# Product bank let go by a VectorE copy to SBUF, with the division of its 4x64 columns on GpSimd, in a causal attention and ternary feed-forward kernel

## The chip, the cores and the metric

The kernel runs on all 8 cores of one Trainium2 chip. Each core works on 2 of the 16 sequences and writes its own part of the output; the cores exchange nothing. The metric is the time of one execution on the device in microseconds, taken from the slowest core.

## The reference, cut to what matters

One transformer layer on x of shape (16, 2048, 1024), with a layer norm without weights ahead of either half:

```python
x = x + attn(layernorm(x)); x = x + ffn(layernorm(x))
# attn: 16 heads, 64 plain + 32 rotary columns for q and k, keys and values from a latent of 256
scores = einsum('bhqd,bhkd->bhqk', q, k) / sqrt(96)      # causal mask
m = max(scores, -1); exp_scores = exp(scores - m)
denom = sum(exp_scores, -1); C = exp(lobo_log)[head]
y = einsum('bhqk,bhkd->bhqd', exp_scores / (denom + C), v)
return y.reshape(b, t, 1024) @ Wo
# ffn: weights rounded to -1, 0, 1 by their mean, activations rounded to 8 bits per row,
#      silu(gate) * up, then down
```

The quantity touched here is `y`: the kernel forms the product of the unnormalised exponentials with `[v, 1]`, so that column 64 of every product is the denominator, and divides afterwards.

## The kernel before

A core runs five stages one after the other: prologue of sequence 0 (`stage_prologue(0)`), attention of sequence 0 (`stage_attention(0)`), the same two for sequence 1, then the feed-forward part over 32 tiles of 128 rows. Between stages every engine waits for the others, and the SyncE queue waits for its stores.

An attention stage is one software pipeline written out by hand in steps. `NMAIN` is 640: 8 pairs of heads times 80 row tiles of scores. Each engine runs its own loop `for x in range(NSTEP)` over the same steps in program order and takes those pieces of work whose step has come; semaphores tie the engines together. A unit is one head and one block of 512 queries, `(p, Q, hd)`; a pair has 8 units, a stage 64, the kernel 128. In what follows units are numbered from 0, eight to a pair, and the step of a unit is counted within a pair of 80 steps. The last products of units 0 to 5 fall on steps 34, 38, 46, 54, 66 and 78 of their pair and those of units 6 and 7 on steps 14 and 30 of the next (`unit_done`).

In a step the engines do the following.

- TensorE: `row_scores` (scores of 128 queries against up to 512 keys, for their maxima only; three PSUM banks, so the tile of step x+4 needs the maximum of step x+1), `key_scores` (the scores again, transposed), a piece of the next pair's query projection (`project`), `transposed_maxima`, and `product`, which accumulates the products of a unit in one PSUM bank, columns 3584 to 3843. There is only one such bank. The first products of the next unit fall three steps after the last products of the one before, and wait for `o_sb`, the semaphore that tells that the bank has been read out (line 880).
- VectorE: `maximum` (line 927, one reduction of a bank), every 10 steps or so `q_times_table` (line 224), and at a unit's last step `normalize` (lines 936 to 961): denominators plus C (947), reciprocal (953), and the product of the 4x64 columns with the reciprocals into `oS` in bf16 (957). In the first sequence it also takes the statistics of sequence 1 (967, 973, 981, 982).
- ScalarE: `exponential` (1019), key evictions, and per weight piece an absolute sum in sequence 0 (1051) or the rounding to fp8 in sequence 1 (1058). The latter waits for GpSimd's `wr` of the same piece (1139), three steps behind it.
- GpSimd: `split` of the maxima into three bf16 parts (1081 to 1088), needed by `transposed_maxima` six steps later; `q_evict` (234, 237, 239); one weight cast per pair at step 40 (1124; in sequence 1 for the first six pairs only); `next_hidden` (1095) and the `wo` cast (1133) in sequence 0; the scaling of a weight piece (1139) in sequence 1, at steps 1, 8, 14, 21, 28, 34, 41, 48, 54, 61, 68 and 74. `q_evict` falls on steps 11, 19, 31, 39, 51, 59, 71 and 79.
- SyncE queue: loads of weight pieces two pieces ahead (735), the store of `oS` to `a_scr` two steps after a unit's last products (792, 793), stores of the rounded weights (802, 803), and in the last steps the loads for the feed-forward part (669, 676).

Of the kernel before, what the change touches and what calls it, by code (L numbers as in the profile page):

```python
# [10 lines left out]
F32 = mybir.dt.float32  # L11
# [4 lines left out]
ALU = mybir.AluOpType  # L16
# [38 lines left out]
def build_program():  # L55
# [39 lines left out]
    def sem(name):  # L95
        return ctx.enter_context(nc.semaphore(name))
# [519 lines left out]
    for x in range(NSTEP):  # L616
        if x in keys_at:
            slot_of_key[keys_at[x]] = len(slot_of_max) + len(slot_of_key)
        if x in maxima_at:
# [8 lines left out]
    m_nm, m_split = sem("m_negmax"), sem("m_split")  # L628
    slot_full, slot_free = sem("slot_full"), sem("slot_free")
    p_done = sem("p_done")  # L630
    o_den, o_rec, o_sb, o_out = (sem("o_den"), sem("o_rec"), sem("o_sb"),
                                 sems("o_out", 2))
    w_in, w_abs = sems("w_in", 4), sem("w_abs")
# [49 lines left out]
    def stage_attention(s):  # L683
# [5 lines left out]
        msp = [sb("msp%d_%d" % (s, b), [128, 512], BF16, sc)  # L689
               for b in range(2)]  # L690
        oS = [sb("oS%d_%d" % (s, b), [128, 256], BF16, sc) for b in range(2)]
        den = [sb("den%d_%d" % (s, b), [128, 8], F32, sc) for b in range(2)]
        wr = [sb("wr%d_%d" % (s, b), [128, 1024], F32, sc) for b in range(4)]
        if s == 1:
# [32 lines left out]
        with nc.Block() as blk:  # L727
            @blk.sync
            def _(sync):
                def load_weights(c):  # L730
                    if s == 0:
                        need(sync, w_abs, c - 3)
                    else:
                        need(sync, t_q, c - 3)
                    sync.dma_start(
                        out=wr[c % 4][:], in_=weight_piece(c)).then_inc(
                            (w_in if s == 0 else t_in)[c % 4], 16)

                for c in range(2):
                    load_weights(c)  # L740
                for x in range(NSTEP):
                    if x in piece_at and piece_at[x] + 2 < 96:
                        load_weights(piece_at[x] + 2)
                    if s == 1 and x in ffn_load:
                        load_ffn_weights(sync, ffn_load[x])
                    p, pos = divmod(x, 80)
                    if pos == 20 and p < (NPAIR if s == 0 else NPAIR - 2):
                        P = NPAIR * s + p + 2
                        sync.wait_ge(wq_bf, P)
                        load_wq(sync, P)  # L750
                    if s == 0 and x < NMAIN and x % 40 == 10:
                        w = x // 40
                        need(sync, a_wo, w)
                        sync.dma_start(
                            out=wo32[:],
                            in_=d["wo"][128 * p:128 * p + 128,
                                        512 * (w % 2):512 * (w % 2 + 1)]
                        ).then_inc(a_wo_in, 16)
                    if s == 0 and x < NMAIN and x % 40 == 30:
                        w = x // 40  # L760
                        sync.wait_ge(a_wo, w + 1)
                        sync.dma_start(out=wo_scr[:, 512 * w:512 * (w + 1)],
                                       in_=wob[:]).then_inc(a_wo_out, 16)
                    if s == 0 and x in next_load:
                        i = next_load[x]
                        need(sync, n_h, i - 3)
                        sync.dma_start(
                            out=xb[i % 4][:],
                            in_=d["x"][1, 128 * i:128 * i + 128, :]).then_inc(
                                n_x_in[i % 4], 16)  # L770
                    if s == 0 and x in next_store:
                        i = next_store[x]
                        sync.wait_ge(n_h, i + 1)
                        sync.dma_start(out=h_scr[128 * i:128 * i + 128, :],
                                       in_=hb[i % 2][:]).then_inc(
                                           n_out[i % 2], 16)
                    if s == 0 and x in next_transpose:
                        i = next_transpose[x]
                        if i == 0:

                            sync.wait_ge(q_ps, 8 * NPAIR)
                            for b in range(2):
                                sync.wait_ge(n_out[b], 16 * 8)
                        sync.dma_start_transpose(
                            out=hT3[:, :, 128 * i:128 * i + 128],
                            in_=h_scr[128 * i:128 * i + 128, :]).then_inc(
                                n_hT[i // 4], 16)
                    if x - 2 in unit_done:
                        p, Q, hd = unit_done[x - 2]
                        U = 8 * (NPAIR * s + p) + 2 * Q + hd  # L790
                        a = 64 * (2 * p + hd)
                        sync.wait_ge(o_sb, U + 1)
                        sync.dma_start(
                            out=a_scr[s, 4 * Q:4 * Q + 4, :,
                                      a:a + 64].rearrange("i q e -> q i e"),
                            in_=oS[U % 2][:].rearrange(
                                "q (i e) -> q i e", i=4)).then_inc(
                                    o_out[U % 2], 16)
                    if s == 1 and x - 5 in piece_at:
                        c = piece_at[x - 5]  # L800
                        wi, a = divmod(c, 32)
                        sync.wait_ge(t_q, c + 1)
                        sync.dma_start(
                            out=w8_scr[wi, :, 1024 * a:1024 * (a + 1)],
                            in_=w8[c % 3][:]).then_inc(t_out[c % 3], 16)
                for b in range(2):
                    sync.wait_ge(o_out[b], 16 * 4 * NPAIR * (s + 1))
                if s == 0:
                    sync.wait_ge(a_wo_out, 16 * 16)
                else:  # L810
                    for b in range(3):
                        sync.wait_ge(t_out[b], 16 * 32)

            @blk.tensor
            def _(tensor):
# [59 lines left out]
                def product(p, Q, hd, j):  # L875
# [1 line left out]
                        tensor.wait_ge(slot_free, NSLOT * s + 1  # L877
                                       + slot_of_key[(p, Q, hd, j)])
                    if j == 0:
                        need(tensor, o_sb, 8 * (NPAIR * s + p) + 2 * Q + hd)  # L880
                    for t in range(max(0, j - 4 * Q), 4):
                        mm = tensor.matmul(  # L882
                            out=S[:, 3584 + 65 * t:3584 + 65 * t + 65],
# [33 lines left out]
            def _(vector):  # L917
# [20 lines left out]
                def normalize(p, Q, hd):  # L938

                    U = 8 * (NPAIR * s + p) + 2 * Q + hd  # L940
                    h = 2 * p + hd
                    n = 80 * p + e_pos[(Q, hd, 4 * Q + 3)]
                    o3 = S[:, 3584:3584 + 260].rearrange(
                        "q (i e) -> q i e", i=4)
                    vector.wait_ge(p_done, NMAIN * s + n + 1)
                    need(vector, o_sb, U - 1)
                    vector.tensor_scalar(
                        out=den[U % 2][:, 0:4].unsqueeze(2),
                        in0=o3[:, :, 64:65],
                        scalar1=c16[:, h:h + 1], scalar2=None,  # L950
                        op0=ALU.add).then_inc(o_den, 1)
                    vector.wait_ge(o_den, U + 1)
                    vector.reciprocal(den[U % 2][:, 4:8],
                                      den[U % 2][:, 0:4]).then_inc(o_rec, 1)
                    vector.wait_ge(o_rec, U + 1)
                    need(vector, o_out[U % 2], 16 * (U // 2))
                    vector.tensor_tensor(  # L957
                        oS[U % 2][:].rearrange("q (i e) -> q i e", i=4),
                        o3[:, :, 0:64],
                        den[U % 2][:, 4:8].unsqueeze(2).to_broadcast(  # L960
                            [128, 4, 64]), ALU.mult).then_inc(o_sb, 1)

                def next_statistics(i, f):
                    if f < 2:
# [99 lines left out]
            def _(gpsimd):  # L1064
# [27 lines left out]
                def next_hidden(i):  # L1092
# [5 lines left out]
                        scalar2=rs[:, i % 4:i % 4 + 1], op0=ALU.add,  # L1098
                        op1=ALU.mult).then_inc(n_h, 1)

                splits, casts = 8 * NPAIR * s, min(NPAIR * s + 2, 16)
                rounded, wos = 0, 0
                hiddens = NST * s
                for x in range(NSTEP):
# [6 lines left out]
                    if at and at[2] in (11, 19):  # L1111
                        P, m = at[0], 2 * at[1] + (at[2] == 19)
                        gpsimd.wait_ge(m_split, splits)
                        need(gpsimd, n_h, hiddens)
                        gpsimd.wait_ge(wq_bf, casts)
                        need(gpsimd, t_c, rounded)
                        need(gpsimd, a_wo, wos)
                        q_evict(gpsimd, 8 * P + m, P, m % 2, m // 2)
                    p, pos = divmod(x, 80)
                    if pos == 40 and p < (NPAIR if s == 0 else NPAIR - 2):  # L1120
                        P = NPAIR * s + p + 2
# [361 lines left out]
```

## Time and profile before

| | |
|---|---|
| median of 3 runs | 2755.83 us (2755.2 to 2988.3) |
| the profiled execution | 2766.86 us; span of its slowest core 2765.2 us |
| cores 0 to 3, span | 2744.0 to 2751.8 us |
| cores 4 to 7, span | 2759.0 to 2765.2 us |
| TensorE busy | 2562.3 us, 93% |
| VectorE busy | 1772.3 us, 64% |
| ScalarE busy | 1235.1 us, 45% |
| GpSimd busy | 610.6 us, 22% |
| DMA engines, mean share | 39.5% |

A row of a table of groups reads: line, engine, operation, output and input, count, then busy microseconds and mean nanoseconds of one, then the idle time of the engine ahead of it and what ended it. A row of a timeline reads: start, duration, engine, line, operation; in brackets the idle time ahead of it and its releaser. PE is TensorE, DVE VectorE, ACT ScalarE, POOL GpSimd. Successive instructions of an engine overlap at their ends, so start to start is the better measure of what one occupies.

### The profile page before, as it was taken

The page shows a single profiled execution, that of the slowest core. Times are in us where ns is not written, and L with a number is a line of the kernel's source. Part 1 is how long each engine was busy: PE and PEld are TensorE (multiplying, and loading weights), DVE is VectorE, ACT ScalarE, POOL GpSimd, SP SyncE. Part 2 cuts the span into 40 slices and gives each one's busy share as a digit, 9 for nine tenths or more (in the row PEclk, how much of TensorE's full clock was granted, in tenths as well). Part 3 has the DMA queues.
Part 4 walks back from the last instruction along what each step waited for, and adds up shares of the span by engine and source line. Part 5 has one row for each costly group of instructions (what it writes and reads, how often), then busy time and mean ns, then how long its engine had stood idle before and what let it go on. Part 6 is the DMA issues. An engine that isn't in the chain of part 4 may idle for free.

```text
span 2765.2 us, 55862 instructions; the slowest of 8 cores (2744.0 to 2765.2 us)
## 1 busy us (share of the span) xinstructions
PE 2562.3 (93%) x16578; PEld 1282.4 (46%) x16578; DVE 1772.3 (64%) x3264; ACT 1235.1 (45%) x2026; POOL 610.6 (22%) x1060
## 2 busy tenths in 40 slices
PE   3899899898899999985999999999999999999997
PEld 1355555554455555552444444444444444444443
DVE  5798898884688888882655556455555555554642
ACT  2589888886588888883111111111111111111110
POOL 3444444431466666540000000000000000000000
PEclk9899999999899999998999999999999999999987
DMA  9456456464354554465223222222223232232321
GB/s 243 124 162 177 131 165 179 129 169 81 102 145 140 144 142 141 132 200 172 57 51 68 61 55 61 54 62 54 65 50 69 48 71 52 68 62 54 62 50 31
DMA packets 395807, 282.18 MB, mean 102 GB/s; under 512 B 312064, under 2 KB 353152, under 8 KB 394624
## 3 DMA queue, kind: packets, MB, share of 16 engines
q1 hardware_dynamic: 395520, 278.60, 39.5%
q8 instruction: 150, 2.46, 0.4%
q14 instruction: 137, 1.12, 0.1%
HBM read 175.78 MB, written 44.04 MB: 79 GB/s over the span
## 4 chain that ended last, share of the span: by engine, by line
PE 53%; DMA 1%; DVE 0%; issue 0%; ACT 0%; DVEq 0%; SPq 0%; ACTq 0%
PE psD L1289 16%; PE psG L1271 16%; PE psU L1271 16%; PE psO L1248 4%; DMA gqT<-gupq 0%; DMA xqT<-xq 0%; DMA aT<-a_scr 0%; DVE h L1356 0%; DVE xq L1367 0%; DVE fst L1326 0%; DVE osb L1417 0%; ACT L1300 0%; DVE x L1322 0%; DVE gup L1377 0%; DVE mx L1380 0%
## 5 line engine op out<-in xcount | busy, mean ns | idle before, releaser
L927 DVE TENSOR_REDUCE nmx<-S 128x1 f32<-128x512 f32 (+3 forms) x1280 | 725.5, 605 | 83.2 <-PE S L823 34.9
L1019 ACT ACTIVATE PT<-S 128x512 bf16<-128x512 f32 (+1 forms) x1152 | 604.4, 577 | 109.7 <-PE S L843 63.0
L1312 ACT ACTIVATE gates<-psG,fg 128x1024 f32<-128x1024 f32 x128 | 142.6, 1114 | 1047.5 <-PE psG L1271 1047.1
L823 PE MATMUL S<-KT,QT 96*128 96x512 bf16 (+3 forms) x1280 | 452.6, 357 | 32.8 <-DVE nmx L927 21.8
L1271 PE MATMUL psG<-w8g,xqT 128*128 128x512 fp8e4 x2048 | 468.8, 382 | 14.7 <-DMA xqT<-xq 14.7
L1289 PE MATMUL psD<-w8d,gqT 128*128 128x512 fp8e4 x2048 | 457.6, 385 | 13.0 <-DMA gqT<-gupq 13.0
L1271 PE MATMUL psU<-w8u,xqT 128*128 128x512 fp8e4 x2048 | 466.6, 381 | 0.0
L843 PE MATMUL S<-QT,KT 128*128 128x512 bf16 (+3 forms) x1280 | 430.4, 347 | 37.5 <-ACT PT L1019 35.7
L1377 DVE TENSOR_TENSOR gup<-psU,gates 128x1024 f32<-128x1024 f32 x128 | 156.8, 1225 | 436.4 <-PE psU L1271 436.4
L209 PE MATMUL S<-w8g,w8u 128*128 128x512 bf16 x1024 | 346.6, 380 | 1.2 <-DVE qtmp L224 1.2
L882 PEld LDWEIGHTS S<-V,PT 128*128 128x128 bf16 x4352 | 248.9, 97 | 177.2 <-issue 45.2
L1289 PEld LDWEIGHTS psD<-w8d,gqT 128*128 128x128 bf16 x2048 | 202.7, 99 | 262.8 <-issue 43.8
L1271 PEld LDWEIGHTS psG<-w8g,xqT 128*128 128x128 bf16 x2048 | 201.6, 99 | 261.3 <-issue 29.3
L882 PE MATMUL S<-V,PT 128*128 128x65 bf16 x4352 | 296.6, 193 | 23.3 <-DVE oS L957 22.2
L1271 PEld LDWEIGHTS psU<-w8u,xqT 128*128 128x128 bf16 x2048 | 201.2, 98 | 244.3 <-issue 11.5
L843 PEld LDWEIGHTS S<-QT,KT 128*128 128x128 bf16 x1280 | 124.7, 97 | 115.8 <-issue 69.9
L823 PEld LDWEIGHTS S<-KT,QT 96*128 96x128 bf16 x1280 | 125.4, 98 | 92.2 <-issue 67.3
L239 POOL TENSOR_TENSOR QT<-qtmp,qswp 32x512 bf16<-32x512 f32 x128 | 161.5, 1261 | 19.2 <-POOL QT L237 5.7
L1380 DVE TENSOR_REDUCE mx<-gup 128x1 f32<-128x1024 f32 x128 | 156.2, 1220 | 13.9 <-DVE gup L1377 0.9
L1417 DVE SCALAR_TENSOR_TENSOR osb<-psD,fd,x 128x1024 f32<-128x1024 f32 x32 | 41.1, 1284 | 156.9 <-PE psD L1289 156.9
L234 POOL COPY qswp<-qtmp 32x512 f32<-32x512 f32 x128 | 78.1, 610 | 267.4 <-DVE qtmp L224 260.7
L209 PEld LDWEIGHTS S<-w8g,w8u 128*128 128x128 bf16 x1024 | 98.7, 97 | 82.4 <-issue 10.5
(102 smaller groups left out, 2395.6 us busy)
## 6 DMA issues: line engine op xcount, KB each, us to landing
wr<-wgT SPq DMA_DIRECT2D x64, 512.0 KB, 5.5
wr<-wuT SPq DMA_DIRECT2D x64, 512.0 KB, 4.8
wr<-wdT SPq DMA_DIRECT2D x64, 512.0 KB, 4.8
w8u<-wqp SPq DMA_DIRECT2D x16, 1024.0 KB, 8.3
fx<-x SPq DMA_DIRECT2D x32, 512.0 KB, 5.5
out<-osb SPq DMA_DIRECT2D x32, 512.0 KB, 6.2
w_scr<-w8o SPq DMA_DIRECT2D x96, 128.0 KB, 1.7
xb<-x SPq DMA_DIRECT2D x16, 512.0 KB, 6.1
```

The source lines that it names most:

```text
L209: return tensor.matmul(out=ps, lhsT=wqb[P % 2][:, a:a + 128], rhs=hT[:, T * k + 512 * c:T * k + 512 * (c + 1)], start=(k == 0), stop=(k == 7))
L239: gpsimd.tensor_tensor(q[64:96, cols], tq[64:96, :], qswp[64:96, :], ALU.add).then_inc(q_ev, 1)
L823: mm = tensor.matmul(out=bank(n % 3, w), lhsT=QT[P % 2][hd][0:96, 128 * i:128 * i + 128], rhs=KT[P % 2][hd][0:96, 512 * c:512 * c + w], st ...
L843: mm = tensor.matmul(out=slot(r, c0, c0 + w), lhsT=KT[P % 2][hd][:, 128 * j:128 * j + 128], rhs=QT[P % 2][hd][:, 512 * Q + off: 512 * (Q + ...
L882: mm = tensor.matmul(out=S[:, 3584 + 65 * t:3584 + 65 * t + 65], lhsT=pt(p, Q, hd, j, t), rhs=V3[:, H * j + 2 * p + hd, 0:65], start=(j == ...
L927: vector.tensor_reduce(out=nmx[U % 2][:, a:a + 1], in_=bank(n % 3, w), axis=AX.X, op=ALU.max, negate=True).then_inc(m_max, 1)
L1019: scalar.activation(out=PT[:, a:a + w], in_=slot(r, 0, w), func=AF.Exp).then_inc(slot_free, 1)
L1271: mm = tensor.matmul(out=ps[:, 512 * n:512 * (n + 1)], lhsT=xqT[t % 2][:, 128 * k: 128 * k + 128], rhs=wsb[:, a:a + 512], start=(k == 0), ...
L1289: mm = tensor.matmul(out=psD[:, 512 * n:512 * (n + 1)], lhsT=gqT[:, 128 * k:128 * k + 128], rhs=w8d[:, a:a + 512], start=(k == 0), stop=(k ...
L1312: scalar.activation(out=gates[u % 2][:], in_=psG[:], func=AF.Silu, scale=fg[:, t:t + 1]).then_inc(f_gate, 1)
L1377: vector.tensor_tensor(gup[:, q4], psU[:], gates[u % 2][:], ALU.mult).then_inc(f_gup, 1)
L1380: vown.count(vector.tensor_reduce(out=mx[:, Q:Q + 1], in_=gup[:, q4], axis=AX.X, op=ALU.max, apply_absolute_value=True))
```

## The change

`normalize` on VectorE first copies all 260 columns of the product bank to a new float32 tile `oF` in SBUF and raises `o_raw`; TensorE's first product of the next unit waits for `o_raw` instead of `o_sb`. The denominators are then read from the copy, and the reciprocal follows as before. The product with the reciprocals leaves VectorE and becomes `scaled` on GpSimd, one step later, at the end of that step's `q_evict` if it has one and ahead of the weight cast and the weight piece of that step. The wait for the store of two units before (`o_out`) goes to GpSimd with it. The store of `oS` moves from two steps after the last products to three.

```diff
@@ stage_attention
+        oF = [sb("oF%d_%d" % (s, b), [128, 260], F32, sc) for b in range(2)]
@@ SyncE
-                    if x - 2 in unit_done:
-                        p, Q, hd = unit_done[x - 2]
+                    if x - 3 in unit_done:
+                        p, Q, hd = unit_done[x - 3]
@@ TensorE, product
                     if j == 0:
-                        need(tensor, o_sb, 8 * (NPAIR * s + p) + 2 * Q + hd)
+                        need(tensor, o_raw, 8 * (NPAIR * s + p) + 2 * Q + hd)
@@ VectorE, normalize
-                    o3 = S[:, 3584:3584 + 260].rearrange(
-                        "q (i e) -> q i e", i=4)
+                    f3 = oF[U % 2][:].rearrange("q (i e) -> q i e", i=4)
                     vector.wait_ge(p_done, NMAIN * s + n + 1)
                     need(vector, o_sb, U - 1)
+                    vector.tensor_copy(out=oF[U % 2][:],
+                                       in_=S[:, 3584:3844]).then_inc(o_raw, 1)
+                    vector.wait_ge(o_raw, U + 1)
                     vector.tensor_scalar(
                         out=den[U % 2][:, 0:4].unsqueeze(2),
-                        in0=o3[:, :, 64:65],
+                        in0=f3[:, :, 64:65],
                         scalar1=c16[:, h:h + 1], scalar2=None,
                         op0=ALU.add).then_inc(o_den, 1)
                     vector.wait_ge(o_den, U + 1)
                     vector.reciprocal(den[U % 2][:, 4:8],
                                       den[U % 2][:, 0:4]).then_inc(o_rec, 1)
-                    vector.wait_ge(o_rec, U + 1)
-                    need(vector, o_out[U % 2], 16 * (U // 2))
-                    vector.tensor_tensor(
-                        oS[U % 2][:].rearrange("q (i e) -> q i e", i=4),
-                        o3[:, :, 0:64],
-                        den[U % 2][:, 4:8].unsqueeze(2).to_broadcast(
-                            [128, 4, 64]), ALU.mult).then_inc(o_sb, 1)
@@ GpSimd
+                def scaled(p, Q, hd):
+                    U = 8 * (NPAIR * s + p) + 2 * Q + hd
+                    gpsimd.wait_ge(o_rec, U + 1)
+                    need(gpsimd, o_out[U % 2], 16 * (U // 2))
+                    gpsimd.tensor_tensor(
+                        oS[U % 2][:].rearrange("q (i e) -> q i e", i=4),
+                        oF[U % 2][:].rearrange("q (i e) -> q i e",
+                                               i=4)[:, :, 0:64],
+                        den[U % 2][:, 4:8].unsqueeze(2).to_broadcast(
+                            [128, 4, 64]), ALU.mult).then_inc(o_sb, 1)
...
                         need(gpsimd, n_h, hiddens)
+                        need(gpsimd, o_sb, outs)
...
                         q_evict(gpsimd, 8 * P + m, P, m % 2, m // 2)
+                    if x - 1 in unit_done:
+                        scaled(*unit_done[x - 1])
+                        outs += 1
```

## Rows read from the trace of the kernel before

**Rows 1.** Busy time by stage: start:end, length, busy and count per engine, clock

```profile
110.00:658.00 548.00, 501.06 (x4728) 293.14 (x4725) 465.68 (x1008) 479.31 (x901) 234.91 (x466) 0.98 0.58 159
726.00:1262.00 536.00, 487.56 (x4701) 284.35 (x4699) 441.81 (x937) 461.74 (x793) 305.24 (x518) 0.99 0.53 153
```

**Rows 2.** Waits of the whole execution: us in total, times, longest

```profile
PE S L843 <- ACT PT L1019: 35.7, 43, 2.6
PE S L882 <- DVE oS L957: 22.2, 43, 3.5
PE S L823 <- DVE nmx L927: 21.8, 86, 0.6
...
ACT w8o L1058 <- POOL wr L1139: 15.4, 18, 1.4
```

**Rows 3.** Timeline around the end of one unit, VectorE

```profile
306.19 0.21 DVE L947 TENSOR_SCALAR den<-S,c 128x4 f32<-128x4 f32 x1
306.50 0.18 DVE L953 RECIPROCAL den<-den 128x4 f32<-128x4 f32 x1
306.85 0.42 DVE L957 TENSOR_TENSOR oS<-S,den 128x256 bf16<-128x256 f32 x1 [0.17 <-DVE den L953]
307.19 0.68 DVE L927 TENSOR_REDUCE nmx<-S 128x1 f32<-128x512 f32 x1
```

**Rows 4.** Timeline around the same end, TensorE

```profile
307.42 0.41 PE L882 MATMUL S<-V,PT 128*128 128x65 bf16 x8 [0.45 <-DVE oS L957]
308.02 0.32 PE L823 MATMUL S<-KT,QT 96*128 96x384 bf16 x1 [0.19 <-DVE nmx L927]
```

**Rows 5.** Groups by shape, VectorE

```profile
L1409 DVE TENSOR_SCALAR gupq<-gup 128x1024 bf16<-128x1024 f32 x128 | 88.9, 694 | 13.6
L957 DVE TENSOR_TENSOR oS<-S,den 128x256 bf16<-128x256 f32 x128 | 54.4, 425 | 26.8 <-DVE den L953 22.2 <-DMA a_scr<-oS 4.4
L1359 DVE TENSOR_SCALAR fg<-fmv,mw 128x1 f32<-128x1 f32 x32 | 6.6, 208 | 0.0
```

**Rows 6.** Groups, GpSimd

```profile
L239 POOL TENSOR_TENSOR QT<-qtmp,qswp 32x512 bf16<-32x512 f32 x128 | 161.5, 1261 | 19.2 <-POOL QT L237 5.7
L1139 POOL TENSOR_SCALAR wr<-wr,sw 128x1024 f32<-128x1024 f32 x96 | 107.6, 1122 | 13.0 <-POOL QT L239 10.0 <-DMA wr<-wdT 2.8 <-DVE nm L932 0.2
L1083 POOL TENSOR_TENSOR nmr<-nm,msp 128x4 f32<-128x4 f32 x128 | 25.9, 203 | 19.2 <-POOL msp L1081 5.9
```

**Rows 7.** Timeline of sequence 1, steps 40 to 46: GpSimd, ScalarE, TensorE

```profile
951.03 1.89 POOL L1124 CAST w8u<-w8u 128x2048 bf16<-128x2048 f32 x1 [0.26 <-POOL QT L239]
952.90 1.12 POOL L1139 TENSOR_SCALAR wr<-wr,sw 128x1024 f32<-128x1024 f32 x1
...
954.17 1.15 ACT L1058 ACTIVATE w8o<-wr,negmagic 128x1024 fp8e4<-128x1024 f32 x1 [1.36 <-POOL wr L1139]
...
955.95 0.27 PE L843 MATMUL S<-QT,KT 128*128 128x256 bf16 x1 [1.14 <-ACT PT L1019]
```

**Rows 8.** Timeline of sequence 1, steps 79 to 86: GpSimd, ScalarE, TensorE

```profile
917.06 0.22 POOL L1088 TENSOR_TENSOR msp<-nmr,msp 128x4 bf16<-128x4 f32 x1
...
918.50 1.15 ACT L1058 ACTIVATE w8o<-wr,negmagic 128x1024 fp8e4<-128x1024 f32 x1 [0.69 <-POOL wr L1139]
...
918.72 0.39 PE L895 MATMUL S<-sb_c_ident,msp 128*128 128x128 bf16 x4
920.28 0.32 PE L843 MATMUL S<-QT,KT 128*128 128x384 bf16 x1 [0.77 <-ACT PT L1019]
```

**Rows 9.** Timeline of the first prologue: VectorE's scaling with and without GpSimd beside it

```profile
45.38 1.90 POOL L347 CAST wosb<-w 128x2048 bf16<-128x2048 f32 x1 [6.23 <-DMA w<-wku]
...
46.22 1.60 DVE L381 TENSOR_SCALAR hb<-xb,mv,rs 128x1024 bf16<-128x1024 f32 x1 [1.84 <-DMA w8g<-hb]
51.12 0.81 DVE L381 TENSOR_SCALAR hb<-xb,mv,rs 128x1024 bf16<-128x1024 f32 x1 [1.74 <-DMA w8g<-hb]
```

**Rows 10.** TensorE's longest wait for the bank, near the end of sequence 1

```profile
1217.16 0.60 PE L882 MATMUL S<-V,PT 128*128 128x65 bf16 x8 [3.46 <-DVE oS L957]
```

More of the change, by code:

```diff
@@ L630, in build_program @@
     p_done = sem("p_done")
+    o_raw = sem("o_raw")
     o_den, o_rec, o_sb, o_out = (sem("o_den"), sem("o_rec"), sem("o_sb"),
@@ L1099, in next_hidden @@
                         op1=ALU.mult).then_inc(n_h, 1)
+                def scaled(p, Q, hd):
[8 more added lines that the diff above has]
+                            [128, 4, 64]), ALU.mult).then_inc(o_sb, 1)
+                outs = 8 * NPAIR * s
                 splits, casts = 8 * NPAIR * s, min(NPAIR * s + 2, 16)
```

## Prediction

> **What bounds the kernel now.** I first read the busy time by stage. Only the two attention stages hold the changed code, and in both TensorE is busy 91% of the time, ScalarE 86 to 87%, VectorE 82 to 85%, GpSimd 43 and 57% [rows 1]. TensorE leads, but three engines are so near each other that a wait taken from one is soon met by the next. The sum of waits says how much there is to win: TensorE waits 22.2 us in 43 places for `oS`, the readout of the product bank, about as much in 86 places for VectorE's maxima, and 35.7 us for ScalarE [rows 2]. So 22 us of 2765 is the most that the freed bank can give at first hand.
>
> The timeline around a unit's end decides what of it arrives. VectorE starts the denominators at 306.19, the reciprocal at 306.50, the division at 306.85 and the next maximum at 307.19; the maximum ends at 307.87 [rows 3]. TensorE starts the next unit's products at 307.42 after 0.45 us of waiting, needs 0.41 us, and then waits again, 0.19 us, for that same maximum, until 308.02 [rows 4]. The pattern repeats: of the 50 boundaries where TensorE has any gap ahead of these products, it meets a gap for a maximum within 0.8 us in 45.
>
> **The freed bank.** In the new code the products can start some 0.14 us after the copy instead of after the division. The row scores behind them still need the maximum of step x+1, and that stands behind `normalize` on VectorE. If `normalize` occupies VectorE as long as before, TensorE moves its 0.45 us from one wait to the other and resumes at 308.02 all the same. At these 45 places the gain is nil but for what `normalize` gets shorter or longer.
>
> Before, it takes 306.19 to 307.19, 1.00 us. After: a copy of 260 columns from PSUM, not in the trace. The nearest row is the division itself, 256 columns from PSUM in 0.425 us [rows 5]: 0.43, and 0.10 to the dependent start (306.19 + 0.21 to 306.50 [rows 3]), 0.53. Then the denominators, now from SBUF, 0.21 by a 128x1 operation of the same kind [rows 5], plus 0.10. Then the reciprocal until the next, independent start, between 0.10 (0.18 less the 0.08 by which the division overlaps its follower) and 0.31 (a dependent start) [rows 3]; I take 0.15. Sum 0.99 against 1.00: no change. Bounds: a copy at the SBUF rate of 694 ns for 1024 columns [rows 5] would take some 0.29 us, 0.14 less; the late start costs 0.16 more. Over 45 places this is -6 to +7 us, taken as 0.
>
> The Trainium skill ("VectorE: DVE Perf Modes", Why PSUM operands drop a tier) holds that an fp32 operand in PSUM leaves VectorE at one element per cycle. By it the 0.43 us stands and the sum keeps its 0; the fast copy would make it -6 us.
>
> The other five gaps are 0.09, 0.42, 0.05, 0.42 and 3.46 us. The four short ones give 1.0 us. One of the 45 is 1.41 us long, because the division waited for a store of two units before; that wait goes to GpSimd, so TensorE gains its excess over 0.45, another 1.0. The 3.46 us [rows 10] has the same cause. But SyncE's store and the weight load behind it still come after the division, and the rounding on ScalarE hangs on that load: between 0 and 3.5 us, half taken, 1.7. Together **-3.7 us** (-2.0 to -5.5).
>
> **GpSimd's new work.** The price of `scaled` from both sides: GpSimd's two-input operation takes 1261 ns for 512 columns and 203 ns for 4 [rows 6], 2.08 ns a column, so 0.73 us for 256; by the one-input slope (1122 ns for 1024) it would be 0.43. I take 0.73 plus a small gap, 0.77. Over 128 units that is 99 us on an engine that idles 43 to 57% of a stage, mostly hidden by its own waits for VectorE. The question is what stands behind it in GpSimd's order.
>
> In sequence 1 two places have no cover. At steps 39 to 41 GpSimd runs `q_evict`, the weight cast of 1.89 us and the weight piece, which ends at 954.02; ScalarE has waited 1.36 us for it in program order, and TensorE then waits 1.14 us for ScalarE [rows 7]. That happens six times. At steps 79 to 81 it is `q_evict`, `split` and the piece: ScalarE waits 0.69, TensorE 0.77 us [rows 8], seven times. `scaled` of units 1 and 5 falls exactly between `q_evict` and the rest, so each chain gets 0.77 us longer, and TensorE waits that much longer: 13 x 0.77 = **+10 us** (13 x 0.43 = 6, up to 13 x 1.26 = 16 if it cost as much as the 512-column row). At other units the operation lands where GpSimd would wait for VectorE, and the other queue touched, SyncE, gets its store one step later, ahead of loads that run two pieces (13 steps) ahead: nothing.
>
> **A wait that the change adds.** VectorE's denominators now read SBUF. In the prologue the same kind of operation takes 0.81 us alone, but 1.60 us when started at 46.22 while a GpSimd cast ran until 47.28 [rows 9]: it stood still until GpSimd was done, 1.06 us, and needed 0.54 more. The denominators before read PSUM and never do that. Units 5 and 7 end in the middle of a `q_evict`, 0.53 us into `normalize` with some 0.48 us of its cast left in 24 cases; less the 0.2 us that the operation lasts anyway, 0.28. Behind it on VectorE stands the maximum for which TensorE waits. In sequence 1 unit 5's delay vanishes in the longer wait above, which leaves 17: 17 x 0.28 = **+4.8 us**. Bounds: nothing, if so small an operation doesn't stand still; or 128 x 0.5 (GpSimd's busy share) x 0.45 us (half a mean operation) = 29 us if every case reached the path.
>
> This is where a rule speaks against the change. The Trainium skill ("SBUF — State Buffer", Who interferes with whom) says that VectorE's two-port modes, open to copies and tensor-scalar operations with source and target in SBUF, share a port pair with GpSimd under an exclusive lock. By it the sum has the +4.8; without it 0. The trace agrees for 1024 columns, and no row shows it for 4.
>
> **The ends of the stages.** From the last product to the store it was 1.08 us (306.19 to the end of the division [rows 3]); now 0.53 + 0.31 + 0.18 + 0.15 + 0.73 = 1.90. Sequence 0 pays 0.8, sequence 1, whose queue is full there, perhaps half: **+1.2 us**.
>
> **Sum.** -3.7 + 0 + 10 + 4.8 + 1.2 = +12.3. The profiled execution took 2766.86 us, 11 above the median of the runs; it would take 2779, and the median goes from 2755.83 to **2768**.
>
> **Rivals.** *The released wait arrives* (faster by less than 2%). TensorE gets back the 22.2 us, the maxima's waits don't grow, and the lengthened chains are absorbed by ScalarE: 2755.8 - 22.2 + 1.2 = 2735, at best. It needs a shorter `normalize`. For it: maxima are not waited for in the remaining boundaries. Against it: 45 of 50.
>
> *No change to be seen.* The small operation is never held and the chains of rows 7 and 8 catch up: -3.7 + 1.2, with half the chain, about 2758.
>
> *GpSimd is dearer.* The held denominators reach the path in most cases (+20) and `scaled` costs 1.26 us (+16): 2755.8 - 3.7 + 16 + 20 + 1.2 = 2789.
>
> *Slower by over 2%.* `split` comes late. At step 80 it ends at 917.28 and TensorE takes it at 918.72 [rows 8], 1.44 us of slack, the thinnest recurring one. If `scaled` took more than that, every unit whose split stands behind it would hold TensorE. It decides from 1.4 us; to cost 56 us over 128 units it would have to be 1.9 us, nearly three times my price: 2812.
>
> **Chances.** My forecast (2760 to 2779) 0.50, no change 0.18, the released wait 0.15, GpSimd dearer 0.14, slower by over 2% 0.03. The range 2738 to 2792 leaves out a tail of the released wait, one of dearer GpSimd and the last case, under 0.2. Some 2%, 55 us, is what a measurement of this kernel can tell from no change; all cases but the last and a far corner of the first rival lie inside: faster 0.01, same 0.95, slower 0.04.
>
> **What would show it.** TensorE's wait for the bank falls from 22 us to about nothing, its wait for maxima rises by 15 to 20 us, and its wait for ScalarE by about 10. ScalarE's wait for the weight piece rises from 15.4 to about 25 us. The copy shows 0.43, `scaled` 0.73 us, and the denominators either 0.21 throughout (then the +4.8 falls) or up to about 0.5 and more in units 5 and 7. I would be wrong if the wait for maxima stayed at 22 us, or if TensorE began to wait for `split`.

## The result, and the profile after

| | before | after |
|---|---|---|
| median, 9 runs each | 2755.20 us | 2764.94 us |
| ratio, with its 95% interval | | 1.0036 [1.0022, 1.0051] |
| attention of sequence 0, median of 8 cores | 547.3 us | 550.9 us |
| attention of sequence 1, median of 8 cores | 543.1 us | 547.8 us |

The change costs 0.36%, 10 us. A stage is taken from its first maximum to its last reciprocal on VectorE's timeline. The two stages grew by 3.6 and 4.7 us, which is nearly all of the loss. Some executions of either kernel run several per cent longer, with a die at a lower granted clock, and the ratio leaves them out; the profiled execution before had a touch of it on cores 4 to 7 (0.973 to 0.977), so that the spans compare on core 1, where 2751.8 us became 2760.6.

TensorE's and ScalarE's waits after (us in total, times, longest), to be read beside [rows 2]:

```profile
PE S L825 <- DVE nmx L929: 52.4, 90, 2.0
PE S L845 <- ACT PT L1016: 42.1, 44, 2.5
...
ACT w8o L1055 <- POOL wr L1152: 21.2, 18, 2.0
```

The wait for the product bank, 22.2 us before, is not in the list any more: TensorE never waits for `oF`. The wait for maxima went from 21.8 to 52.4 us, 8 more than the bank's wait had been. The wait for ScalarE rose by 6.4 us, and ScalarE's wait for GpSimd's weight pieces by 5.8.

The same kind of boundary as [rows 3] and [rows 4], unit 5 of a pair, on VectorE, TensorE and GpSimd:

```profile
308.73 0.42 DVE L948 COPY oF<-S 128x260 f32<-128x260 f32 x1
309.26 0.52 DVE L951 TENSOR_SCALAR den<-oF,c 128x4 f32<-128x4 f32 x1
309.89 0.18 DVE L957 RECIPROCAL den<-den 128x4 f32<-128x4 f32 x1
309.99 0.69 DVE L929 TENSOR_REDUCE nmx<-S 128x1 f32<-128x512 f32 x1
...
309.36 0.41 PE L884 MATMUL S<-V,PT 128*128 128x65 bf16 x8
310.82 0.32 PE L825 MATMUL S<-KT,QT 96*128 96x384 bf16 x1 [1.06 <-DVE nmx L929]
...
309.15 0.60 POOL L237 CAST QT<-qtmp 64x512 bf16<-64x512 f32 x1
```

TensorE runs the products at once, with no wait, and then stands 1.06 us for the next maximum where it stood 0.45 + 0.19 before. `normalize` occupies VectorE from 308.73 to 309.99, 1.26 us. The denominators took 0.52 us and ended at 309.78, 0.03 after GpSimd's cast at 309.75.

The new operations over the whole execution (line, form, count, busy, mean ns, then idle time before):

```profile
L948 DVE COPY oF<-S 128x260 f32<-128x260 f32 x128 | 53.8, 420 | 40.9 <-PE S L884 38.9 <-issue 0.8 <-DVE nmv L970 0.5
L951 DVE TENSOR_SCALAR den<-oF,c 128x4 f32<-128x4 f32 x128 | 41.2, 322 | 13.7
L1102 POOL TENSOR_TENSOR oS<-oF,den 128x256 bf16<-128x256 f32 x128 | 78.3, 612 | 161.5 <-DVE den L957 143.9 <-POOL QT L239 10.0 <-DMA a_scr<-oS 4.3
```

The denominators' durations, least, median and greatest:

```profile
L951 DVE TENSOR_SCALAR den<-oF,c x128: 228/230/1334, 131.5 to 1269.9; 128x4 f32<-128x4 f32 x128
```

At 230 ns each they would have been busy 29.4 us; they were busy 41.2. The 11.8 us between lie in 39 units of this core (39 to 43, by core), in each of which GpSimd was at work: 12 units with 4.3 us in sequence 0, 27 with 7.5 us in sequence 1.

The uncovered chain of [rows 7], after:

```profile
958.48 0.61 POOL L1102 TENSOR_TENSOR oS<-oF,den 128x256 bf16<-128x256 f32 x1 [0.27 <-POOL QT L239]
959.04 1.89 POOL L1137 CAST w8u<-w8u 128x2048 bf16<-128x2048 f32 x1
960.90 1.12 POOL L1152 TENSOR_SCALAR wr<-wr,sw 128x1024 f32<-128x1024 f32 x1
...
962.17 1.15 ACT L1055 ACTIVATE w8o<-wr,negmagic 128x1024 fp8e4<-128x1024 f32 x1 [1.99 <-POOL wr L1152]
...
963.95 0.27 PE L845 MATMUL S<-QT,KT 128*128 128x256 bf16 x1 [1.78 <-ACT PT L1016]
```

The division stands ahead of the cast; ScalarE waits 1.99 us in place of 1.36 and TensorE 1.78 in place of 1.14, 0.63 and 0.64 more.

### The profile page after: what moved, and what is told of

It is laid out like the page before. It is cut to its first block, busy times and chain, and to the rows that moved or that the text cites. A ratio compares the mean times of both kernels' runs of the same rounds, so it can differ in the third digit from the quotient of the medians.

```text
span 2760.6 us, 56229 instructions; the slowest of 8 cores (2749.0 to 2760.6 us)
## 1 busy us (share of the span) xinstructions
PE 2539.5 (92%) x16578; PEld 1280.2 (46%) x16578; DVE 1786.5 (65%) x3264; ACT 1236.1 (45%) x2026; POOL 685.2 (25%) x1188
## 4 chain that ended last, share of the span: by engine, by line
PE 52%; DMA 1%; DVE 0%; issue 0%; ACT 0%; DVEq 0%; SPq 0%; ACTq 0%
PE psD L1302 16%; PE psG L1284 16%; PE psU L1284 16%; PE psO L1261 4%; DMA gqT<-gupq 0%; DMA xqT<-xq 0%; DMA aT<-a_scr 0%; DVE h L1369 0%; DVE xq L1380 0%; DVE fst L1339 0%; DVE osb L1430 0%; ACT L1313 0%; DVE x L1335 0%; DVE gup L1390 0%; DVE fmv L1355 0%
## 5 line engine op out<-in xcount | busy, mean ns | idle before, releaser
L825 PE MATMUL S<-KT,QT 96*128 96x512 bf16 (+3 forms) x1280 | 451.5, 356 | 63.0 <-DVE nmx L929 52.4
L1302 PE MATMUL psD<-w8d,gqT 128*128 128x512 fp8e4 x2048 | 449.4, 380 | 12.9 <-DMA gqT<-gupq 12.9
L1261 PE MATMUL psO<-wosb,aT 128*128 128x512 bf16 x512 | 118.2, 385 | 15.9 <-DMA aT<-a_scr 15.9
```

The lines of the kernel that those rows point to most:

```text
L825: mm = tensor.matmul(out=bank(n % 3, w), lhsT=QT[P % 2][hd][0:96, 128 * i:128 * i + 128], rhs=KT[P % 2][hd][0:96, 512 * c:512 * c + w], st ...
L1261: mm = tensor.matmul(out=psO[:, 512 * n:512 * (n + 1)], lhsT=aT[t % 2][:, 128 * k:128 * k + 128], rhs=wosb[:, E * k + 512 * n:E * k + 512 ...
L1302: mm = tensor.matmul(out=psD[:, 512 * n:512 * (n + 1)], lhsT=gqT[:, 128 * k:128 * k + 128], rhs=w8d[:, a:a + 512], start=(k == 0), stop=(k ...
```

## The experiments

Each was timed against the kernel before; times below are the ratio times 2756 us, so 0.1% is 2.8 us. `normalize` is measured from the start of its first operation to the start of the next maximum, as the mean of the 122 to 124 units where VectorE did not idle in front of that maximum.

| kernel | ratio to before [95%] | `normalize`, us | sequence 0, us | sequence 1, us |
|---|---|---|---|---|
| before | | 1.06 | 547.3 | 543.1 |
| the change | 1.0036 [1.0022, 1.0051] | 1.06 | 550.9 | 547.8 |
| e1_psum_den | 0.9993 [0.9982, 1.0004] | 0.96 | 545.4 | 543.5 |
| e2_scaled_later | 1.0029 [1.0019, 1.0039] | 1.11 | 555.8 | 542.2 |
| e3_divide_on_vector | 1.0369 [1.0351, 1.0387] | 1.94 | 599.8 | 596.4 |
| e4_gpsimd_alone | 1.0024 [1.0013, 1.0035] | 1.05 | 546.1 | 550.5 |
| e5_psum_free | 0.9974 [0.9965, 0.9983] | 0.76 | 540.0 | 543.1 |
| e6_recip_later | 0.9974 [0.9964, 0.9985] | 0.47 | 535.0 | 545.6 |
| e7_both | 0.9918 [0.9904, 0.9931] | 0.47 | 535.5 | 530.2 |
| e8_no_division | 0.9965 [0.9951, 0.9979] | 0.96 | 544.7 | 536.5 |
| e9_bank_late | 0.9965 [0.9950, 0.9979] | 0.96 | 544.7 | 536.5 |
| e10_psum_den_later | 0.9972 [0.9951, 0.9993] | 0.96 | 546.0 | 537.7 |
| e11_free_later | 0.9948 [0.9933, 0.9962] | 0.76 | 540.3 | 534.0 |
| e12_more_slack | 0.9900 [0.9884, 0.9916] | 0.47 | 536.3 | 523.1 |

Theory A: the early bank gains nothing by itself, since TensorE then waits for the maximum behind `normalize`; the loss is GpSimd's work in chains that have no cover, and the denominators that GpSimd holds up. Rival B: only the chains. Rival C: the early bank is worth its 22 us, and something else eats it.

**The held denominators.** e1_psum_den:

```diff
-                        in0=f3[:, :, 64:65],
+                        in0=o3[:, :, 64:65],
@@ TensorE, product
                         need(tensor, o_raw, 8 * (NPAIR * s + p) + 2 * Q + hd)
+                        need(tensor, o_den, 8 * (NPAIR * s + p) + 2 * Q + hd)
```

> The changed kernel, but the denominators are read from the PSUM bank again, still behind the copy and waiting for it as before; the bank is let go when they are through. Same number of VectorE instructions in the same order; only the source of the 128x4 operation differs, so GpSimd can't hold it up. Theory A (held denominators reach the path): in the changed kernel they lasted up to 1334 ns in place of 230 in some 41 of 128 units, about 12 us in all; without that TensorE's wait for maxima falls from 52 to about 43 us and the kernel is 5 to 8 us faster than the changed one, about +3 us over the kernel before. Rival B (GpSimd's lengthened chains are the whole loss, the held operation is covered): no faster than the changed kernel, +10 us over the kernel before.

It was 12 us faster than the change (1.0036 - 0.9993), more than expected, and no slower than the kernel before. Its denominators and TensorE's wait for maxima:

```profile
L953 DVE TENSOR_SCALAR den<-S,c 128x4 f32<-128x4 f32 x128 | 28.4, 222 | 13.7
...
PE S L825 <- DVE nmx L930: 33.6, 85, 0.8
```

Two things changed: the source of one 128x4 operation, and the bank, which is let go one such operation later (e9_bank_late below shows that such a delay costs nothing). The denominators last 222 ns throughout, and the 12 us are of the size of the 11.8 us by which they had been held. The intervals of the two ratios leave some 7 to 17 us, and the stages give 9.8: sequence 0 got 5.5 us shorter, all that had been held there, and sequence 1 4.3 us, a little over half of its 7.5. So most of the held time had reached the path. Rival B is out.

**GpSimd's work by itself.** e4_gpsimd_alone leaves the kernel before as it is and adds an operation of the same form in GpSimd's order:

```diff
+                    if x - 1 in unit_done:
+                        p, Q, hd = unit_done[x - 1]
+                        extra(8 * (NPAIR * s + p) + 2 * Q + hd)
```

> The kernel before, unchanged on every other engine, with one additional GpSimd operation per unit of the same form as the new division (128x256 bf16 from 128x256 float32 by a broadcast 128x4), at the same place of GpSimd's order; its result is used by nothing. Theory A: 0.61 us more in each of the 13 uncovered chains, 5 to 8 us over the kernel before, ScalarE's wait for the weight piece at about 21 us. Rival B: GpSimd idles about half the stage and nothing is seen, within 2 us of the kernel before.

6.6 us slower, all of it in sequence 1, where the chains are:

```profile
PE S L847 <- ACT PT L1023: 41.9, 42, 2.6
...
ACT w8o L1062 <- POOL wr L1162: 21.8, 17, 2.2
...
PE S L886 <- DVE oS L961: 20.9, 41, 3.7
```

The bank's wait is as before, and the other two rose by 6, as after the change.

**Moving GpSimd's work.** e2_scaled_later:

```diff
-                    if x - 1 in unit_done:
-                        scaled(*unit_done[x - 1])
+                    # behind the weight piece of the step
+                    if x - 4 in unit_done:
+                        scaled(*unit_done[x - 4])
@@ SyncE
-                    if x - 3 in unit_done:
+                    if x - 5 in unit_done:
```

> The changed kernel with the division on GpSimd four steps after a unit's last products and behind the weight piece of that step, so that it no longer stands between q_evict and the weight cast, the split or the weight piece; the store is two steps later. Theory A: the two chains in sequence 1 (13 places) go back to their old length, ScalarE's wait for the weight piece falls from 21 to about 15 us, TensorE's wait for ScalarE from 42 to about 36, and the kernel is about 6 us faster than the changed one (+4 us over the kernel before). Rival B (held denominators are the whole loss): unchanged, +10 us over the kernel before.

Only some 2 us faster than the change, and the two intervals overlap; the time by itself decides nothing. The rows do:

```profile
PE S L825 <- DVE nmx L929: 57.1, 90, 2.4
PE S L845 <- ACT PT L1016: 34.1, 46, 2.5
...
ACT w8o L1055 <- POOL wr L1149: 14.9, 22, 1.4
...
L951 DVE TENSOR_SCALAR den<-oF,c 128x4 f32<-128x4 f32 x128 | 46.9, 366 | 13.7
```

The chains went back to their old length and sequence 1 got 5.6 us shorter. But GpSimd is now at work when other units' denominators start, and they were held for 46.9 - 29.4 = 17.5 us in place of 11.8; sequence 0, which has no such chain, got 4.9 us longer. Two effects of one move, of opposite sign. e10_psum_den_later makes the same move where nothing can be held:

> e1_psum_den with GpSimd's division four steps after the last products and behind the weight piece. Nothing else; GpSimd can't hold VectorE in it. Theory A (two chains in sequence 1, 13 places, 0.61 us each): sequence 1's attention gets 7 to 8 us shorter, sequence 0's stays, the kernel is about 10 us faster than the kernel before, as e8_no_division that has no division at all. Rival (the 15 us between e6_recip_later and e7_both is what the place is worth by itself): 15 us less, 17 us faster than before.

Against e1_psum_den, sequence 1 went from 543.5 to 537.7 us, 5.8 where 7 to 8 were expected, and sequence 0 stayed within 0.6. The whole is 7.7 us faster than before, 2 us short of e8_no_division below; the interval is wide (2 to 14 us), but the rival's 17 us lie outside it.

**The bank itself.** e8_no_division is e1_psum_den without GpSimd's part: the bank is let go after the denominators, the division is left out, and the store sends zeros:

```diff
-                    if x - 1 in unit_done:
-                        scaled(*unit_done[x - 1])
@@ SyncE
-                        sync.wait_ge(o_sb, U + 1)
+                        sync.wait_ge(o_rec, U + 1)
```

> e1_psum_den without GpSimd's part: the division is left out and the store sends a tile of zeros as soon as the reciprocals are there, so the attention's output is zero. What is left of the change is the bank let go after copy and denominators. Theory A with added terms: e1_psum_den less the 6.6 us that e4_gpsimd_alone cost, about 8 us faster than the kernel before. Rival C (the freed bank is worth its 22 us): 20 us or more faster. Rival (the freed bank is worth nothing): the time of the kernel before.

9.6 us faster than before, as added up. e9_bank_late then holds the bank back:

```diff
-                        need(tensor, o_den, 8 * (NPAIR * s + p) + 2 * Q + hd)
+                        need(tensor, o_rec, 8 * (NPAIR * s + p) + 2 * Q + hd)
```

> e8_no_division with TensorE's first product of a unit waiting for the reciprocals instead of the denominators, so the bank is let go 0.3 us later, about 1.0 us after normalize begins, nearly as late as in the kernel before (1.09); normalize itself is as long. The division is left out as in e8_no_division. Theory A (the next maximum behind normalize sets TensorE, and it ends some 1.6 us after normalize begins, while the products between need 0.4 us): the wait for the bank comes back with 10 us or so and the wait for maxima falls by as much; the time stays that of e8_no_division within 3 us. Rival C (the freed bank is what gained there): 8 to 10 us lost, the time of the kernel before.

The ratio is the same, 0.9965, and so are both stages. First e8_no_division's waits, then e9_bank_late's:

```profile
PE S L826 <- DVE nmx L931: 33.6, 86, 0.8
...
PE S L886 <- DVE den L953: 1.1, 3, 0.5
```

```profile
PE S L826 <- DVE nmx L931: 19.9, 79, 0.6
...
PE S L886 <- DVE den L959: 15.1, 42, 0.8
```

Fourteen microseconds of waiting change their name and nothing else. Rival C is out: whether the product bank comes free 0.7 or 1.0 us after `normalize` begins makes no difference, and a still earlier release, at the copy, could save no more than the 1.1 us for which TensorE still waits in e8_no_division. What e8_no_division gains over the kernel before is then not the bank. It goes with a `normalize` shorter by 0.10 us on average (1.06 to 0.96; by the medians of the units 1.01 to 0.95), part of which is the wait for `oS`'s store that left VectorE, 4.4 us over the execution [rows 5]. No run takes the shorter work and the lost wait apart.

**The length of `normalize`.** e3_divide_on_vector has the early bank and the division on VectorE, from the copy:

> The bank let go by the copy as in the changed kernel, but the division stays on VectorE, reading the copy; GpSimd does nothing new and the store is where it was. TensorE gets the bank as early as in the changed kernel. Theory A (what TensorE waits for is the next maximum behind normalize, so only its length on VectorE counts): normalize grows from 1.00 to about 1.4 us; at 45 boundaries that is 16 us, with the held denominators some 20 us over the kernel before. Rival C (the early release of the bank is worth its 22 us and only GpSimd's part spoils it): 5 to 15 us faster than the kernel before.

102 us slower, five times what was expected. The division and the denominators of it, and TensorE's wait for maxima:

```profile
L961 DVE TENSOR_TENSOR oS<-oF,den 128x256 bf16<-128x256 f32 x128 | 81.0, 633 | 23.7 <-DVE den L957 22.9 <-DMA a_scr<-oS 0.6
L951 DVE TENSOR_SCALAR den<-oF,c 128x4 f32<-128x4 f32 x128 | 47.3, 370 | 14.1 <-DVE oF L948 0.5
...
PE S L825 <- DVE nmx L929: 123.1, 135, 2.5
```

`normalize` grew by 0.88 us, not 0.4: with both inputs in SBUF the division took 633 ns on average where the one from PSUM took 425 [rows 5], and the denominators were held too. Of 128 x 0.88 = 113 us, 102 arrived. But not all of that is waiting. TensorE's work itself got longer, as the two stages show beside [rows 1] (TensorE's busy time comes first, the granted clock after the five engines):

```profile
110.00:709.00 599.00, 512.84 (x4728) 303.69 (x4728) 510.34 (x1068) 485.51 (x901) 235.47 (x467) 0.96 0.51 145
775.00:1370.00 595.00, 514.60 (x4714) 301.89 (x4714) 495.00 (x1009) 470.42 (x793) 306.06 (x525) 0.95 0.50 140
```

With these longer waits TensorE was granted the lower of its two clock levels, 1.2 GHz in place of 2.4, for 108 us of the two stages, against 43 us in the kernel before (medians of the cores), and it was busy 1028 us in place of 995 with the same matmuls (medians of the six cores whose records are complete). By this estimate some 33 of the 102 us go with the clock, and the other 69 are some six tenths of the 113 us. The direction of theory A holds and its pass share was wrong.

e5_psum_free shortens it by starting the denominators without waiting for the copy:

```diff
-                    vector.wait_ge(o_raw, U + 1)
                     vector.tensor_scalar(
...
+                    vector.wait_ge(o_raw, U + 1)
                     vector.wait_ge(o_den, U + 1)
                     vector.reciprocal(den[U % 2][:, 4:8],
```

> As e1_psum_den, but the denominators from PSUM don't wait for the copy: nothing stands between the two, and normalize gets shorter on VectorE by the 0.10 us between a result and its use and the 0.08 us by which successive instructions overlap, about 0.18 us. Theory A, sharpened by e3_divide_on_vector (0.9 us more in normalize over 128 units, 115 us, cost 102 us): each unit passes some 0.9 of it on, 128 x 0.18 x 0.9 = 20 us less than e1_psum_den, about 22 us faster than the kernel before. With the pass share of 45 boundaries that the prediction used: 8 us less, 10 us faster than before. Rival C (the time at which the bank is free is what counts): the bank comes 0.2 us sooner at best where TensorE doesn't wait any more, no change against e1_psum_den, 2 us faster than before.

The 20 us from nine tenths did not come. It is 5 us faster than e1_psum_den, all in sequence 0: 5.4 us of 64 x 0.20 = 12.8 there, four tenths. e6_recip_later puts the reciprocal behind the next maximum:

> As e5_psum_free, with the reciprocal put behind the maximum of the next step, so that only the copy and the denominators stand ahead of that maximum. VectorE does the same work; the next maximum starts about 0.1 to 0.2 us earlier, and the one behind it as much later. Theory A for the tight places (TensorE waits for the maximum right behind normalize): a few us more, 3 to 10 us faster than e5_psum_free. If it is VectorE's work in a whole unit that counts and not its order: no change against e5_psum_free.

No faster as a whole, but the stages part: sequence 0 gained 5.0 us, sequence 1 lost 2.5. VectorE at the same boundary:

```profile
302.53 0.42 DVE L950 COPY oF<-S 128x260 f32<-128x260 f32 x1
302.86 0.21 DVE L952 TENSOR_SCALAR den<-S,c 128x4 f32<-128x4 f32 x1
302.99 0.68 DVE L930 TENSOR_REDUCE nmx<-S 128x1 f32<-128x512 f32 x1
```

and the waits of e6_recip_later:

```profile
PE S L845 <- ACT PT L1023: 60.0, 57, 2.9
ACT w8o L1062 <- POOL wr L1159: 29.9, 17, 3.1
PE S L825 <- DVE nmx L930: 11.1, 41, 0.6
```

TensorE's wait for maxima is down to 11.1 us; its wait for ScalarE is up to 60.0, and behind it stands GpSimd's chain. The reading is that a step in which TensorE is quicker only arrives sooner at the weight piece that isn't ready; e7_both and e11_free_later test it. The clock has a part in sequence 1 too: TensorE stood at 1.2 GHz for 33 us there, against 17 in e1_psum_den and 19 in e7_both.

**The two together.** e7_both is e6_recip_later with the division at the later place:

> e6_recip_later with GpSimd's division four steps after the last products and behind the weight piece, as in e2_scaled_later. With the denominators read from PSUM GpSimd can't hold VectorE, so the whole of the two chains shows: TensorE's wait for ScalarE falls by some 8 us and the kernel is 5 to 8 us faster than e6_recip_later. Rival: e2_scaled_later gained only 2 us because the chains were worth no more; then 2 us here.

15 us faster than e6_recip_later, twice what was expected, all in sequence 1 (545.6 to 530.2). e11_free_later, the same without the later reciprocal, tells why:

> e5_psum_free with GpSimd's division at the later place: e7_both without the later reciprocal. In sequence 0 putting the reciprocal later was worth 5 us; in sequence 1 it was worth nothing as long as the chains over GpSimd stood. If the chains hid it, e7_both's sequence 1 (530 us) needs it and this kernel's takes about 535 us, the whole some 10 us slower than e7_both, 13 us faster than before; if not, as fast as e7_both in sequence 1.

With the chains out of the way, 0.20 us less in `normalize` takes sequence 1 from 537.7 to 534.0 us, and the later reciprocal to 530.2. Both had been worth nothing there while the chains stood (543.5, 543.1, 545.6). So of the 15 us some 6 are the chains (e10_psum_den_later) and the rest gains that they had hidden, among them some 4 us of TensorE's busy time that came back with the clock (495.9 to 491.9 us in sequence 1).

e12_more_slack lets ScalarE round a weight piece two steps later:

```diff
-                    if s == 1 and x - 3 in piece_at:
+                    if s == 1 and x - 5 in piece_at:
@@ SyncE, store of the rounded piece
-                    if s == 1 and x - 5 in piece_at:
+                    if s == 1 and x - 7 in piece_at:
```

> e7_both, with ScalarE's rounding of a weight piece two steps later in sequence 1 (five steps behind GpSimd's scaling instead of three) and the store of the rounded piece two steps later. ScalarE waits 20 us for GpSimd's pieces in e7_both and TensorE 50 us for ScalarE. Theory A: with two more steps (1.6 us) of slack ScalarE's wait nearly goes and TensorE's falls by some 10 us: 8 to 15 us faster than e7_both, about 1.2% faster than the kernel before. Rival: ScalarE is busy 86% of the stage and only meets the same work later: no change.

```profile
PE S L845 <- ACT PT L1023: 36.2, 53, 2.6
...
ACT w8o L1062 <- POOL wr L1156: 2.6, 6, 0.5
```

ScalarE's wait for the pieces is gone and TensorE's for ScalarE 13 us smaller; the kernel gained 5 us by the ratios, 7 by sequence 1, less than the 8 to 15 expected. It is the best of all, 1.0% faster than the kernel before and 1.4% faster than the change.

## Why the prediction was right, and where a step missed

The forecast was +12 us and the median rose by 10; both lie within the bound of 2% that was called no change. The released wait went where it was said to go, as [rows 3] and [rows 4] had it and as e9_bank_late shows. But three terms were off, and not in the same direction: the bank's came out 6 us better than forecast and the chains' 2 to 3, the held denominators' some 7 us worse. That the sum fits to 2 us is in part luck.

- *The freed bank, 0 and -3.7 us.* Right that the bank itself brings nothing. The length of `normalize` was forecast as 0.99 against 1.00 us; without the held denominators it is 0.96, and the kernel before has 1.06 on average, since its waits for the store count too (by medians 0.95 against 1.01). e8_no_division puts this part at -9.6 us. The term was too small by 6 us.
- *Copy, 0.43 us.* It took 0.420 on average, so the fast copy, put at 0.29 us (0.33 by the slope between the two SBUF rows of [rows 5]), did not appear. The Trainium skill ("VectorE: DVE Perf Modes", Why PSUM operands drop a tier) keeps VectorE at one element per cycle for an fp32 operand in PSUM, and the trace agrees.
- *GpSimd's chains, +10 us.* The mechanism and the places were right, the size high: the operation took 0.612 us, not 0.73, and 13 x 0.61 is 7.9. e4_gpsimd_alone measured 6.6, and e8_no_division to e1_psum_den 7.7.
- *The held denominators, +4.8 us.* This is the term that was mis-sized most: 12 us by the ratios and 9.8 by the stages (e1_psum_den). The 0.28 us at a unit was right (0.52 in place of 0.23 us in most of units 5 and 7). What was wrong is the count: 17 places, with all else absorbed, while 39 units were held. Of these 23 were units 5 and 7, with 7.6 us, and 16 were units 0, 1 and 3, with 4.2 us; one unit lasted 1.33 us. e3_divide_on_vector's expectation came out five times too small partly by the same count of places, and partly because it put the division and the clock at what they were before. The Trainium skill ("SBUF — State Buffer", Who interferes with whom) has the engine that issues second blocked for the whole of the other's instruction. The trace agrees for an operation of 4 columns as for one of 1024: in the timeline above it ends 0.03 us after GpSimd's. By the same section of the Trainium skill a VectorE instruction with two SBUF inputs contends with a GpSimd instruction that reads SBUF. The trace agrees here too: of e3_divide_on_vector's 128 divisions the median lasted 426 ns, as from PSUM, and 51 lasted 491 to 1282 ns, each of them until 0.27 to 0.29 us after the end of a GpSimd operation.
- *The stage ends, +1.2 us.* Sequence 0's tail from last denominators' start to the store's issue was 1.17 us (656.88 to 658.05) and is 1.93 (659.57 to 661.50, from the copy's start), the 0.8 forecast. It is too small to be told in the time.
- *Waits.* The wait for maxima was forecast to rise by 15 to 20 us and rose by 31. Without the holding it rises by 12 (e1_psum_den has 33.6 us), so that the other 19 are the held denominators'. The waits for ScalarE and for the weight pieces were forecast to rise by about 10 us each and rose by 6.4 and 5.8.

Split by the runs: -9.6 for the shorter `normalize` and the lost store wait, +7.7 for the division on GpSimd (e8_no_division to e1_psum_den), +12 for the held denominators. These are three steps on one way from the kernel before to the change, so they must add up to +10; what checks them from outside is the 6.6 us of e4_gpsimd_alone and the 11.8 us of held time.

What stays open: why shortening `normalize` pays four tenths or less per microsecond while lengthening it costs nine tenths, or six tenths without the clock's part. The waits show that TensorE's time goes to ScalarE instead, but no run loosened ScalarE in sequence 0.

## What to carry to other kernels

When a wait ends at the last of several operations on an engine, look at what the waiting engine needs next: if that stands behind the same operations, letting the first one go early only renames the wait, and what pays is the engine's time, in work and in order. An operation put on an engine that idles half the time is paid for at the few places where its queue has no slack; look for those in the waits of the other engines before choosing the step. And, as these runs show, a small VectorE operation that reads SBUF can be stopped until GpSimd's current one is through (up to 1334 ns), while the same operation from PSUM is not (221 to 224 ns); after moving such work, read the greatest duration, not only the median.

## What was not expected of the hardware

The smallest tensor-scalar operation is held as fully as a large one: 128x4 elements lasted 228 ns at least and 1334 ns at most, and each of the 39 long ones ended 0.02 to 0.03 us after a GpSimd operation. A division with both inputs in SBUF ran 424 to 1282 ns for the same 256 columns, median 426, mean 633. And a move that lengthens no operation (e2_scaled_later) raised the held time from 11.8 to 17.5 us only by where GpSimd's work came to lie.
